# Expert layers routed and scattered by pairs of batches, and another order in the last layers

## The diff under test

Expert layers. Routing works on four pairs of batches in turn: a pair's logits, choice, weights, ranks and rows are made, and its eight scatters follow, while the next pair is routed. A row in DRAM is now expert x 4096 + rank, so it needs no total over all tokens; the buffer grows from 6144 to 32768 rows, and the loads of the loop take their first row from a table (`source`) by a register. The gather rows are computed separately (`row_back`). The norm of the layer is written out so that gate products stand between its centre and variance products; the variance products of all pairs share banks 4 and 5. In the tile loop the next two tiles are loaded and turned between the up and the down products, and the turns back of the pair before follow the next up products. The zero fill of the DRAM rows moves from GpSimd's queue to SyncE's, 32 transfers in place of 6. In the tail, the RWKV inversion, quotient and projection move into the next round, post, the second variance and its square go between the second feed-forward's up products, the additions of SSM and the first feed-forward come ahead of the RWKV sums, and one of three table loads a round is gone.

```diff
             on = lambda layer: live(rnd, turn[layer])
             for what in ("center", "variance"):
                 order += [(what, layer, b[layer]) for layer in (SSM, RWKV, FFN1, FFN2) if on(layer)]
-            if live(rnd, OUT):
-                order.append(("wkv_out", rnd - OUT))
             if on(SSM):
                 order.append(("gates", b[SSM]))
             if on(FFN1):
                 order += [(what, FFN1, b[FFN1], c) for c in range(HC) for what in ("gate", "up")]
+            if live(rnd, OUT):
+                order.append(("wkv_out", rnd - OUT))
             if on(RWKV):
                 order += [(what, b[RWKV]) for what in ("keys", "values", "recept")]
             if on(SSM):
                 order.append(("pre", b[SSM]))
-            if on(FFN2):
-                order += [(what, FFN2, b[FFN2], c) for c in range(HC) for what in ("gate", "up")]
-            if on(SSM):
-                order.append(("post", b[SSM]))
+            for c in range(HC):
+                if on(FFN2):
+                    order += [(what, FFN2, b[FFN2], c) for what in ("gate", "up")]
+                if on(SSM) and c < 2:
+                    order.append((("post", "variance2")[c], b[SSM]))
             if on(FFN1):
                 order.append(("down", FFN1, b[FFN1]))
-            if on(SSM):
-                order.append(("variance2", b[SSM]))
             if on(FFN2):
...
             for layer in (SSM, RWKV, FFN1, FFN2):
                 if on[layer]:
                     variance(layer, b[layer])
-            if live(rnd, OUT):
-                wkv_projected(rnd - OUT)
             if on[SSM]:
                 gates(b[SSM])
             if on[FFN1]:
                 gates_and_ups(FFN1, b[FFN1])
+            if live(rnd, OUT):
+                wkv_projected(rnd - OUT)
             if on[RWKV]:
                 time_mixed(b[RWKV])
             if on[SSM]:
                 pre(b[SSM])
             if on[FFN2]:
-                gates_and_ups(FFN2, b[FFN2])
+                gates_and_ups(FFN2, b[FFN2], range(1))
             if on[SSM]:
                 post(b[SSM])
+            if on[FFN2]:
+                gates_and_ups(FFN2, b[FFN2], range(1, 2))
+            if on[SSM]:
+                variance2(b[SSM])
+            if on[FFN2]:
+                gates_and_ups(FFN2, b[FFN2], range(2, HC))
             if on[FFN1]:
                 downs(FFN1, b[FFN1])
-            if on[SSM]:
-                variance2(b[SSM])
             if on[FFN2]:
                 downs(FFN2, b[FFN2])
 
...
         for rnd in range(ROUNDS):
             b = {layer: rnd - turn[layer] for layer in LAYER}
             on = {layer: live(rnd, turn[layer]) for layer in LAYER}
-            if rnd:
-                act.preload_act_table_set("natural_log_exp_and_others")
             for layer in (SSM, RWKV, FFN1, FFN2):
                 if on[layer]:
                     square(layer, b[layer])
             for layer in (SSM, RWKV, FFN1, FFN2):
                 if on[layer]:
                     roots(layer, b[layer])
+            if live(rnd, OUT):
+                invert(rnd - OUT)
             act.preload_act_table_set("silu_and_others")
             if on[SSM]:
                 act.wait_ge(fold_kept, ONE + 7)
@@ -493,15 +496,16 @@
             if on[SSM]:
                 tanh(b[SSM])
             if on[FFN2]:
-                silu(FFN2, b[FFN2])
+                silu(FFN2, b[FFN2], range(1))
+            if on[SSM]:
+                square2(b[SSM])
+            if on[FFN2]:
+                silu(FFN2, b[FFN2], range(1, HC))
             act.preload_act_table_set("natural_log_exp_and_others")
+            if on[SSM]:
+                roots2(b[SSM])
             if on[RWKV]:
                 weights(b[RWKV])
-            if on[SSM]:
-                square2(b[SSM])
-                roots2(b[SSM])
-            if on[RWKV]:
-                invert(b[RWKV])
 
     @block.vector
     def _(dve):
@@ -649,25 +653,24 @@
                 mix(b[RWKV], 1)
                 mix(b[RWKV], 2)
             if live(rnd, OUT):
-                add_wkv(rnd - OUT)
+                quotient(rnd - OUT)
             if on[SSM]:
                 states(b[SSM])
             if on[FFN1]:
                 hidden(FFN1, b[FFN1])
+            if live(rnd, OUT):
+                add_wkv(rnd - OUT)
             if on[RWKV]:
                 exponents_of(b[RWKV])
             if on[FFN2]:
                 hidden(FFN2, b[FFN2])
-            if on[RWKV]:
-                sums(b[RWKV])
+            if on[SSM]:
+                add_ssm(b[SSM])
             if on[FFN1]:
                 add_down(FFN1, b[FFN1])
             if on[RWKV]:
+                sums(b[RWKV])
                 numerator(b[RWKV])
-            if on[SSM]:
-                add_ssm(b[SSM])
-            if on[RWKV]:
-                quotient(b[RWKV])
             if on[FFN2]:
                 add_down(FFN2, b[FFN2])
         dve.wait_ge(added[FFN2], ONE + B)
...
+ROUTE_WEIGHT, ROUTE = 24, 31
+ZERO_DMAS = E * N // (8 * P)
...
     @block.sync
     def _(sp):
         sp.dma_start(experts, s.expert_w).then_inc(weights_in, 16)
         sp.wait_ge(weights_in, ONE + 16)
+        sp.wait_ge(sources_known, ONE + 1)
         sp.wait_ge(scattered, 16 * TOK)
+
+        def load(tile, u):
+            at_row = sp.value_load(source[0:1, bass.ds(tile, 1)], min_val=0, max_val=E * N - R)
+            sp.dma_start(tile_in[:, u, :].rearrange("p (m f) -> p m f", m=2),
+                         s.moe_in[bass.ds(at_row, R), :].rearrange("(m p) f -> p m f", p=P)).then_inc(loaded[u], 16)
+
+        for u in range(2):
+            load(u, u)
         with sp.Fori(0, TILES_MOE // 2) as pair:
             t = pair * 2
             for u in range(2):
-                sp.wait_ge(turned, ONE + t)
-                sp.dma_start(tile_in[:, u, :].rearrange("p (m f) -> p m f", m=2),
-                             s.moe_in[bass.ds(t * R + u * R, R), :].rearrange("(m p) f -> p m f", p=P)).then_inc(loaded[u], 16)
+                sp.wait_ge(turned, ONE + t + (u + 1))
+                load(t + (u + 2), u)
 
...
+        def centers(p):
+            if p > 1:
+                pe.wait_ge(s.normed, ONE + done + 2 * (p - 1))
+            for u in range(2):
+                mm = pe.matmul(cent_banks(p)[:, u, :], s.cent[:, :], s.x[:, batch(2 * p + u)], start=True, stop=True)
+            mm.then_inc(s.cent_ready, 1)
+
+        def variances(p):
+            pe.wait_ge(s.squared, ONE + first_pair + p + 1)
+            if p:
+                pe.wait_ge(s.logged, ONE + first_pair + p)
+            for u in range(2):
+                mm = pe.matmul(var_banks[:, u, :], s.avg[:, :], s.rs[:, batch(2 * p + u)], start=True, stop=True)
+            mm.then_inc(s.var_ready, 1)
+
+        def gates(p):
+            pe.wait_ge(s.normed, ONE + done + 2 * p + 2)
+            if p > 1:
+                pe.wait_ge(rows_ready, ONE + p - 1)
+            for n in range(TP):
+                i = p * TP + n
+                mm = pe.matmul(logits(p)[:, n, :], s.xn[:, i * P:(i + 1) * P], s.gate_w, start=True, stop=True)
+            mm.then_inc(logits_ready, 1)
+
+        def tokens(p):
+            if p < 2:
+                pe.wait_ge(s.normed, ONE + done + 2 * p + 6)
+            elif p == 2:
+                pe.wait_ge(s.logged, ONE + first_pair + PAIRS)
+            else:
+                pe.wait_ge(tokens_scaled, ONE + 2)
+            for b in (2 * p, 2 * p + 1):
+                for n in range(4):
+                    i = 4 * b + n
+                    mm = pe.transpose(token_bank(b)[:, n * P:(n + 1) * P], s.xn[:, i * P:(i + 1) * P], s.ident)
             mm.then_inc(tokens_turned, 1)
+
+        def ranks(p):
+            of_pair = chosen_b[:, p * TP * E:(p + 1) * TP * E]
+            pe.wait_ge(chosen_b_ready, ONE + p + 1)
+            pe.matmul(rank(p).rearrange("p i e -> p (i e)"), before_b, of_pair, start=True, stop=True)
+            pe.matmul(totals(p).rearrange("p i e -> p (i e)"), ones_b, of_pair, start=True, stop=True).then_inc(ranked, 1)
+
+        centers(0)
+        centers(1)
+        variances(0)
+        variances(1)
+        centers(2)
+        gates(0)
+        centers(3)
+        variances(2)
+        gates(1)
+        variances(3)
+        tokens(0)
+        pe.wait_ge(constants, ONE + 2)
+        ranks(0)
+        gates(2)
+        tokens(1)
+        ranks(1)
+        gates(3)
+        tokens(2)
+        ranks(2)
+        tokens(3)
+        ranks(3)
         pe.wait_ge(tokens_scaled, ONE + B)
-        with pe.Fori(0, TILES_MOE // 2) as pair:
-            t = pair * 2
+
+        def turn(u):
+            for m in range(2):
+                mm = pe.transpose(s.bank(u)[:, m * P:(m + 1) * P], tile_in[:, u, m * P:(m + 1) * P], s.ident)
+            mm.then_inc(turned, 1)
+
+        for u in range(2):
+            pe.wait_ge(loaded[u], ONE + 16)
+            turn(u)
+
+        def up(t, u):
+            pe.wait_ge(xt_ready, ONE + t + (u + 1))
```

(309 more changed lines are left out.)

159 lines of the change are left out of this document (50 added, 109 removed).

## The computation

```python
def _L0_ffn_ref(x, gate_w, gate_b, w1, b1, w2, b2):        # the expert layer; E = 8, K = 2, H = 512
    logits = jnp.einsum('bsd,de->bse', x, gate_w) + gate_b
    scores = jax.nn.softmax(logits, axis=-1)
    topk_s, topk_i = jax.lax.top_k(scores, K)
    onehot = jax.nn.one_hot(topk_i, n_exp, dtype=scores.dtype)
    dispatch = jnp.einsum('bske,bsk->bse', onehot, topk_s)
    xf, wf, out = x.reshape(-1, Dx), dispatch.reshape(-1, n_exp), jnp.zeros_like(xf)
    for i in range(n_exp):
        wi = wf[:, i:i + 1]
        h = jax.nn.relu(xf * wi @ w1[i] + b1[i])
        y = h @ w2[i] + b2[i]
        out = jnp.where(wi > 0, y, out)                    # the chosen expert with the highest index stays
    return out.reshape(Bx, Sx, Dx)

x = L0_attn_a_x                                            # 8 batches x 512 tokens x 128, float32
x = x + _L0_attn_a_ref(_layernorm(x), ...)                 # grouped-query attention with ALiBi
x = x + _L0_ffn_ref(_layernorm(x), ...)                    # expert layer
x = x + _L0_attn_b_ref(_layernorm(x), ...)                 # attention with a compressive memory
x = x + _L0_ffn_ref(_layernorm(x), ...)                    # expert layer again, same weights
x = x + _L1_attn_a_ref(_layernorm(x), ...)                 # SSM: gates, a scan over time, tanh, its own norm
x = x + _L1_ffn_ref(_layernorm(x), ...)                    # down(silu(gate(x)) * up(x)), hidden 384
x = x + _L1_attn_b_ref(_layernorm(x), ...)                 # RWKV: wkv in log space, receptance, output
x = x + _L1_ffn_ref(_layernorm(x), ...)                    # the same feed-forward again
return x
```

## The kernel as it stood

| | before |
|---|---|
| median of 3 runs | 2261.56 us (2258.54 to 2261.78) |
| profiled execution, its own time | 2261.74 us |
| span of its profile | 2260.1 us |
| PE busy | 1780.7 us (79%) |
| DVE busy | 1426.0 us (63%) |
| ACT busy | 1030.7 us (46%) |
| POOL busy | 872.1 us (39%) |

### Its profile

The page is one execution under the profiler, slowest core; times in us unless marked ns, Lnnn a source line. Parts: engine busy times, 40 slices in busy tenths (PEclk is TensorE's granted clock), DMA queues, the critical chain, the costliest instruction groups (busy, mean ns, idle before and its releaser), DMA issues. The chain is left out here.

```text
span 2260.1 us, 63541 instructions
## 1 busy us (share of the span) xinstructions
PE 1780.7 (79%) x26584; PEld 1047.6 (46%) x26584; DVE 1426.0 (63%) x2477; ACT 1030.7 (46%) x1789; POOL 872.1 (39%) x894
## 2 busy tenths in 40 slices
PE   6999999975386368998998898899753862779886
PEld 1222222224275136776777677677642751324332
DVE  3888888834142278887888888888341421467774
ACT  3687787861032143444434444443210320666654
POOL 2444444401412355565655655655014123011110
PEclk8899999996698679999999999999966985889998
DMA  4000000011121100000000000000101211000000
GB/s 173 7 1 1 2 1 2 1 38 42 51 56 47 28 1 18 21 18 8 22 23 8 18 20 20 9 22 22 54 36 50 56 47 28 1 0 5 10 5 19
DMA packets 38104, 55.92 MB, mean 25 GB/s; under 512 B 9040, under 2 KB 31696, under 8 KB 37328
## 3 DMA queue, kind: packets, MB, share of 16 engines
q1 hardware_dynamic: 30576, 34.25, 4.8%
q0 software_dynamic: 7264, 17.84, 2.8%
HBM read 25.84 MB, written 15.73 MB: 18 GB/s over the span
## 5 line engine op out<-in xcount | busy, mean ns | idle before, releaser
L1052 DVE TENSOR_REDUCE work<-psum 128x1 f32<-128x512 f32 x512 | 325.5, 685 | 68.1 <-PE psum L890 55.5
L983 ACT ACTIVATE work<-psum 128x512 f32<-128x512 f32 x512 | 277.8, 597 | 90.4 <-PE psum L901 78.7
L890 PE MATMUL psum<-work 32*128 32x512 bf16 x1024 | 197.8, 394 | 13.2 <-POOL work L832 6.0
L901 PE MATMUL psum<-work 32*128 32x512 bf16 x1024 | 200.3, 384 | 8.6 <-ACT work L983 8.5
L1515 ACT ACTIVATE work<-psum 128x512 f32<-128x512 f32 x128 | 76.5, 597 | 248.6 <-PE psum L1274 248.5
L1625 POOL TENSOR_TENSOR work<-work,w 128x512 f32<-128x512 f32 x128 | 139.9, 1093 | 118.6 <-DVE work L1704 113.1
L1274 PE MATMUL psum<-xn,w 128*128 128x256 f32 x512 | 151.6, 422 | 32.8 <-DVE work L1708 23.4
L1635 POOL TENSOR_TENSOR work<-work 64x512 f32<-64x512 f32 x128 | 162.5, 1270 | 21.3 <-PE psum L1296 13.5
L913 PE MATMUL psum<-work 128*32 128x512 f32 x1024 | 137.2, 608 | 4.9 <-ACT work L983 4.9
L2040 POOL DMA_INDIRECT moe_in<-rs,work x64 | 62.8, 981 | 193.7 <-DVE work L2174 174.8
L890 PEld LDWEIGHTS psum<-work 32*128 32x128 bf16 x1024 | 44.9, 92 | 193.3 <-DVE work L1052 115.7
(11 more groups left out here) (317 smaller groups left out, 4043.0 us busy)
## 6 DMA issues: line engine op xcount, KB each, us to landing
sq<-work SPq DMA_DIRECT2D x320, 32.0 KB
work<-expert_w SPq DMA_DIRECT2D x2, 4120.0 KB, 12.9
work<-moe_in SPq DMA_DIRECT2D x48, 128.0 KB, 2.4
moe_out<-work POOLq DMA_DIRECT2D x48, 128.0 KB, 2.5
w<-weights SPq DMA_DIRECT2D x1, 3421.0 KB, 11.6
moe_in<-sq POOLq DMA_DIRECT2D x6, 512.0 KB, 7.5
x<-x_in SPq DMA_DIRECT2D x1, 2048.0 KB, 7.9
out<-x SPq DMA_DIRECT2D x8, 256.0 KB, 2.0
```

What stands on the lines that cost most here:

```text
L890: mm = pe.matmul(bank_of("max", n), qop[rows(r), Q % QBUF, part, qt * P:(qt + 1) * P], kop[rows(r), Q // KV % 2, part, :], start=part == 0 ...
L901: mm = pe.matmul(bank_of("exp", n), kop[rows(r), Q // KV % 2, part, kt * P:(kt + 1) * P], qop[rows(r), Q % QBUF, part, :], start=part == 0 ...
L983: act.activation(E[:, kt % 2, r, :], bank_of("exp", n), ACT.Exp).then_inc(exped, 1)
L1052: dve.tensor_reduce(mx[:, Q % 2, qt, r:r + 1], bank_of("max", n), AX.X, ALU.max).then_inc(maxed, 1)
```

## Forecast, written ahead of the run

The prediction took a routing and scatter chain to bound the stretch before each expert loop, TensorE with small gaps the loop, TensorE and a round-end wait the last layers. Savings of 34 + 20 + 25 = 79 us gave 2183 us, range 2150 to 2220.

## Timing with the edit

New time over old: 0.9648, so faster.

The changed kernel takes 2179.39 us (median of 4 runs, 2178.17 to 2183.62); the kernel before took 2260.05 us in the same series (2257.56 to 2261.78). The ratio is 0.9648, with a 95% interval of 0.9634 to 0.9663: 80 us, or 3.5%, faster. The forecast was 2183 us.

A forecast was written before the change was run, and what follows sets the result against it.

The forecast's parts named there:

- The scatters cost 1.29 us each and stay: Expert layers: GpSimd's 32 scatters keep their price of 1.29 us each; only their start moves.
- A pair's routing takes about 10 us: Expert layers: about 25 small operations per pair, estimated 10 us, keep up with the pair's eight scatters, 10 us.
- The first scatter comes at about 540 us: Expert layers: first scatter at about 540 us instead of 557.65, saving 17 us per layer, 34 in all.
- The gaps of the tile loop close: Tile loop: turns placed between close TensorE's gaps, 9.50 to some 8.5 us a pair; 24 at most, 20 taken.
- A full round of the last layers loses 4 to 5 us: Last layers: RWKV work moved a round on, one table load fewer; 25 us over about five rounds with edges.
- The step that failed took 13.7 us: Last layers: 13.7 us between last up product and centre products, with RWKV inversion and quotient ahead of the next round.
- The strongest way to a slower kernel: Expert layers cost 15 us more each and last-layer rounds wait for the last addition: 2275 us; slower given 0.04.
- The larger zero fill ends long before the first scatter: Start of the kernel: the larger zero fill of DRAM rows ends long before the first scatter; no size given.
- the sum of 79 us: Whole kernel: 34 us from routing, 20 from the loop and 25 from the last layers make 79 us saved.

## Review

### Why the prediction was right in its sum, and wrong in two of its terms

The main cause of the 80 us: in each expert layer GpSimd's 32 scatters, 40 us in a row, start after the first of four pairs of batches is routed and run beside the routing of the other three. The first scatter starts 19.4 us after VectorE's first product of the norm instead of 46.0, and the last scatter ends 28 us earlier in the execution (569.6 against 597.7). With that overlap alone taken away (GpSimd waits for the rows of all pairs), the kernel took 2234.7 us, 0.9901 of the kernel before, where the full change is 0.9648: 57 of the 80 us hang on it (interval about 50 to 64).

- The scatters cost 1.29 us each and stay, and only their start moves. Right: first to last took 40.1 us before and 40.2 after. The routing did not get shorter either: from the first product of the norm to the last rows it is 47.1 us against 45.7 (557.19 - 510.08, 557.36 - 511.65).
- A pair's routing takes about 10 us and keeps up with its eight scatters. Right: rows of successive pairs come 9.5 us apart, eight scatters take 10.1, and GpSimd never waits after its first scatter. Cutting the data to a quarter did not cut the operations to a quarter: one over 64 elements takes 0.22 us, one over 256 took 0.42. The Trainium skill, VectorE: DVE Perf Modes, section on the TRN2 errata, gives (N + 151)/0.96 ns for a float32 addition of two tensors. As an estimate that makes 0.22 and 0.42 us for 64 and 256 elements, and the traces agree.
- The first scatter comes at about 540 us, which saves 17 us per layer. This step failed by size: it was 529.5, and 26.6 to 27.2 us were saved per layer (53.8 in all to the first scatter, not 34). The 540 had no sum behind it, so which part of it was too dear is only known in part. The gate products of the first pair were one: in the kernel before, 32 of them took 13.8 us, 0.43 each, at a granted clock of 0.50 behind 4.00 us of idle TensorE; put among the norm, eight take 1.85 us, 0.23 each, where the old price makes 3.5. The lines, first before, then after (timelines of TensorE, x64 is 32 products):

```profile
524.43 13.82 PE L1979 MATMUL psum<-w,xn 128*128 128x8 f32 x64 [4.00 <-DVE xn L129]
```

```profile
513.18 1.85 PE L2019 MATMUL psum<-w,xn 128*128 128x8 f32 x16
...
528.66 3.56 PE L2019 MATMUL psum<-w,xn 128*128 128x8 f32 x16 [4.74 <-DVE work L2306]
```

  With gate products and routing of the first pairs put behind the norm again, the first scatter came 6 us later a layer and the ratio went to 0.9718, so the place among the norm is worth 13 to 16 us and going by pairs the rest. That is 6 of the 9 to 10 us by which the forecast missed in each layer.
- The gaps of the tile loop close, so that a pair of tiles takes 8.5 us in place of 9.5, 20 us in all. Nearly right: 8.7 to 8.8 us a pair and 16.7 us. The gaps around the turns closed, but a new one of 0.7 us opened: the copy of the next weights waits until the down product's result has left, and the next up product waits for the copy. With the old loop order alone put back the pair took 9.50 us again and the kernel 14 us longer (interval about 8 to 20), so the order explains this term within the interval.
- A full round of the last layers loses 4 to 5 us, over five rounds and with the edges 25 us. This failed by size: it gave 12.6 us, and with the old order of the last layers alone put back that stretch took 10.6 us longer and the kernel 12. The step that failed took 13.7 us, from the round's last product of the second feed-forward's gates and ups to the next centre products, for time that could be won. They are the length of a chain through ScalarE and VectorE. TensorE worked beside it (last up product, the SSM's output products, down products and the first two centre products) and waited only 3.39 us at its end. Nor was it the RWKV inversion and quotient that stood ahead: that wait ended with the SSM addition, behind sums and numerator in VectorE's fixed order, and the quotient started only as it ended. (The product that ends at 2047.19 in the trace before, read as the last up product, is the last gate product.)

  In the changed kernel the wait came back one step on: sums, numerator and last addition precede the next round's first norm multiplication, and TensorE waited 2.44 us for the bank that this addition frees. Full rounds went from 36.7 us (mean of three) to 35.0. The sum was not set against TensorE's own work either: the full round of 35.7 us before, the only one at a granted clock of 1.00 throughout, held 31.9 us of it, which leaves 3.8 to win, and all parts run together in four rounds of the twelve, not five. At that clock a round takes 34.4 us after the change, TensorE busy 31.4. The two other full rounds before took 37.0 and 37.4 us, TensorE busy 33.4 and 33.6 for the same 74 instructions at a mean granted clock of 0.95. Over the whole stretch TensorE's busy time fell from 295.9 to 287.0 us for the same 628 instructions, so only 3.7 of the 12.6 us are waiting as such; how much of the rest the shorter waits brought through the clock is not shown by a run of its own. With the numerator moved one round later, the kernel took 0.9598 of the one before, 11 us less again, and a full round 33.7 us, TensorE busy 31.6.
- The strongest way to a slower kernel was that small operations and added waits cost 15 us more per expert layer and that each round of the last layers waits for the last addition. The first half did not come; the second did, at 2.4 us a round, where the kernel before already waited 3.4 us for another addition.
- The larger zero fill ends long before the first scatter. Right: SyncE issued its 32 transfers between 42 and 99 us, and the first attention layer ended no later than before (first norm product at 510.1 against 511.7).

So the sum of 79 us was met by luck: routing, 20 us too low, made up for tail and loop, 16 too high. The mechanism of the main term was right, its size and the split were not.

The Trainium skill, Perfetto Trace Analysis, section Optimization Strategy, says that where a kernel has several regimes with different most-contended engines, interleaving the regimes can pay. Here it was worth the 57 us: VectorE's routing and GpSimd's issuing, which ran one behind the other, now run together.

### What to carry to other kernels

Where one engine prepares a list and another works it off item by item, look for what makes the first item wait for the whole list; here it was a row number that needed a total over all tokens, and a roomier layout in DRAM (expert x 4096 + rank) removed the need at the price of a larger zero fill in idle time. Cutting the preparation in four may make it longer, so count on the overlap alone: what is won is at most the part of the preparation that lies behind its first piece (here 28.7 us a layer, of which 27 came). A stretch of a chain in which an engine does not appear is not its idle time (13.7 us of chain here, 3.4 us of wait): read the wait in that engine's own timeline. Before it is counted as gain, subtract the engine's busy time from the round's length, and follow each engine's fixed order past the gap to see which addition or bank ends the next wait.

### What the runs showed of the hardware

The same gate product (128x8 float32 out, 128 x 128 weights) took 0.43 us after 4.0 us of idle TensorE, 0.45 us after 4.7 us, and 0.23 us right behind other products. The windows over such stretches: the 32 products of the kernel before; eight of the changed kernel behind centre products; eight of the changed kernel behind the 4.7 us (the number behind the POOL column, PEclk, is the granted clock, 1.00 for 2.4 GHz, 0.50 for 1.2 GHz):

```profile
core 0: us, PE busy (x) PEld busy (x) DVE busy (x) ACT busy (x) POOL busy (x), PEclk, DMA share, GB/s
524.50:538.00 13.50, 13.50 (x64) 13.50 (x65) 0.00 (x0) 0.00 (x0) 0.00 (x0) 0.50 0.00 0
```

```profile
513.20:515.00 1.80, 1.80 (x18) 1.80 (x17) 1.23 (x1) 1.05 (x2) 0.00 (x0) 1.00 0.00 0
...
528.70:532.20 3.50, 3.50 (x17) 3.50 (x18) 2.80 (x13) 0.26 (x1) 2.15 (x2) 0.50 0.05 19
```

Ahead of the 4.0 us of idle time the products of the norm had run at 1.00; behind it the clock was 0.50 for all of the 13.5 us. With the gate products put behind the norm's last products, with no idle time between, 16 took 3.64 us at 1.00:

```profile
520.80:524.20 3.40, 3.40 (x33) 3.40 (x32) 1.37 (x2) 2.17 (x2) 0.00 (x0) 1.00 0.00 0
```

The Trainium skill, TensorE: Matmul & The Clock Gate, Part 1, describes a gate that halves the array's clock when TensorE was idle; these rows agree. A wait of 3.39 us in the last layers of the kernel before was followed by 0.74 in one full round and by 1.00 in the next (windows 2063 to 2068 us and 2100 to 2104 us), where the same wait came again.

A price read at one place was wrong by two at another.

GpSimd's scatters were as even beside VectorE's busy routing as alone: 1.26 us apart in both. Most took 0.96 us; in the first expert layer one took 1.4 us, in both kernels, at a time when VectorE copied 1030 columns (at 563.2 us before, 561.4 after).
